# Exact integer codes in a dequantised product, a stacked bias pass, and a new order of work in a two-layer kernel

## The edit

1. fc1 multiplies the codes minus 128, which are exact in f16, by the high and low half of h: two passes instead of three. The column scale is given to ScalarE's silu as its per-partition scale. The f32 weights, their high half (ScalarE) and their low half (GpSimd) are no longer made, and the load of the scales, broadcast over all partitions, becomes four columns of `vecs`.
2. The down bias is one f16 pass over 40 stacked rows: high weights, low weights, zeros, high weights again, against high bias, high bias, zeros, low bias. VectorE makes the stack (three more small operations per batch), and ScalarE casts each chunk of it to f16 (four more).
3. The low halves and the layer-1 norms are divided between VectorE, GpSimd and ScalarE by row: GpSimd takes 20 low halves of 32 instead of 16, and 6 norms of 16 instead of 8.
4. The order of the calls on all engines, the waits that go with it and the table of PSUM banks are new.

```diff
-def build(nc, x, w0, w1s, vecs, q1, q2, s1, s2, b2, gup, down, db, out):
+def build(nc, x, w0, w1s, vecs, q1, q2, s2, b2, gup, down, db, out):
...
+        wrow = sb("wrow", [P, BT, STACK])
+        wrow16 = sb("wrow16", BE, f16)
+        halved16 = hT_lo[0:STACK, :]
...
-        LOWS_BY_POOL = (1, 1, 1, 1, 1, 1, 1, 1, 1, 1, 1, 1, 1, 1, 1, 1)
+        LOWS_BY_POOL = (1, 1, 2, 2, 1, 1, 0, 1, 2, 1, 2, 0, 1, 2, 2, 2)
+        NORMS_BY_POOL = (0, 0, 1, 0, 1, 0, 0, 1, 1, 0, 0, 0, 1, 1, 0, 0)
...
-            def fc1_low():
-                pool.wait_ge(fc1_hi_ready, 1)
-                g.tensor_tensor(fc1_lo[:, :], fc1_w[:, :], fc1_hi[:, :], ALU.subtract).then_inc(fc1_lo_ready, 1)
+            def fc1_integers():
+                pool.wait_ge(ffn1_in, 16)
+                g.tensor_scalar(fc1_int[:, :], q1_sb[:, :], -ZERO_POINT, None, ALU.add).then_inc(fc1_ready, 1)
...
-                g.tensor_scalar(db2[:, :], db_sb[:, :], 2.0, None, ALU.mult).then_inc(l1w_ready, 1)
+                link(g.tensor_scalar(db2[:, :], db_sb[:, :], 2.0, None, ALU.mult))
+                link(g.tensor_copy(db16[:, :], db2[:, :]))
+                g.tensor_tensor(db16[THIRD:STACK, :], db2[THIRD:STACK, :], db16[THIRD:STACK, :], ALU.subtract)\
+                    .then_inc(l1w_ready, 1)
...
-            def fc1_high():
-                act.wait_ge(fc1_ready, 1)
-                a.copy(fc1_hi[:, :], fc1_w[:, :]).then_inc(fc1_hi_ready, 1)
...
                 a.activation(hidden[c][f], FC1_BANK[FB * c + f], ACT.Silu,
+                             scale=vecs_sb[:, S1 + f:S1 + f + 1],
                              bias=vecs_sb[:, FC1B + f:FC1B + f + 1]).then_inc(y_ready, 1)
...
+            def weights_f16(c):
+                act.wait_ge(use_done, use_count("weights", c))
+                a.copy(halved16[:, chunk(c)], USE_BANK["weights", c][0:STACK, :]).then_inc(w16_ready, 1)
...
             wv_high()
             attention_weights_hi()
+            second_norm(0)
             x_hi(0)
-            second_norm(0)
-            fc1_high()
             h_columns(0)
+            k_hi(0)
+            values_hi(0)
+            hidden_rows(0, 0)
+            hidden_rows(0, 1)
+            hidden_rows(0, 2)
+            hidden_rows(0, 3)
             x_hi(1)
             h_columns(1)
...
-                v.tensor_tensor(wrow[:, :, :], first[:, :, :], second[:, :, :], ALU.add).then_inc(w_ready, 1)
+                w, low, again = (wrow[:, :, k:k + EXPERTS] for k in (0, EXPERTS, THIRD))
+                link(v.tensor_tensor(w, first[:, :, :], second[:, :, :], ALU.add))
+                v.tensor_copy(again, w)
+                link(v.tensor_copy(wrow16[:, :, :], w))
+                v.tensor_tensor(low, w, wrow16[:, :, :], ALU.subtract).then_inc(w_ready, 1)
...
             def fc1(c, f, *free):
-                three(FC1_BANK[FB * c + f], fc1_hi[:, w], fc1_lo[:, w], hT_hi[:, chunk(c)],
-                      hT_lo[:, chunk(c)]).then_inc(fc1_done, 1)
+                mm(FC1_BANK[FB * c + f], fc1_int[:, w], hT_hi[:, chunk(c)], start=True, stop=False)
+                mm(FC1_BANK[FB * c + f], fc1_int[:, w], hT_lo[:, chunk(c)], start=False, stop=True)\
+                    .then_inc(fc1_done, 1)
...
             def down_bias(c):
-                mm(SUM_BANK[c], db2[:, :], halved[0:EXPERTS, chunk(c)], start=False, stop=False)
+                pe.wait_ge(w16_ready, c + 1)
+                mm(SUM_BANK[c], db16[:, :], halved16[:, chunk(c)], start=False, stop=False)
...
-            fc1(0, 0, (h32_ready, 1))
-            fc1(0, 1, (xt_lo_ready, 1))
-            h_columns(2, (h32_ready, 2))
+            fc1(0, 0)
+            fc1(0, 1)
+            fc1(0, 2)
+            x_columns(1, (A_lo_ready, 1))
+            fc1(0, 3, (h32_ready, 1))
+            h_columns(1, (xt_lo_ready, 1))
+            fc2(0, (v_lo_ready, 1))
...
-            gate_side(31, (use_act, act_read("out", 1, 0)))
-            down_side(26)
-            fill(("headsum", 1, 1), (glu_ready, 29))
-            turn_back(2, (glu_ready, 30))
-            up_side(29, (gt_ready, 3))
-            up_side(30, (act_ready, 29))
-            down_side(27)
-            up_side(31, (x2_ready, 2))
-            down_side(28)
-            fill(("out", 1, 1), (glu_ready, 31))
+            up_side(31, (gt_ready, 3))
+            gate_side(31, (glu_ready, 29))
+            down_side(27)
+            down_bias(3)
+            down_side(28)
+            turn_back(2, (glu_ready, 30))
             down_side(29)
             down_side(30)
```

More of the change, by code:

```diff
@@ L130, in build @@
         down_sb = sb("down_sb", [P, EXPERTS, P])
-        db_sb = sb("db_sb", [EXPERTS, P])
-        db2 = sb("db2", [EXPERTS, P])
+        db_sb = sb("db_sb", [STACK, P])
+        db2 = sb("db2", [STACK, P])
+        db16 = sb("db16", [STACK, P], f16)
         x1n = xn
@@ L207, in build @@
[L207 to L225, removed]
+        X_BANK = (BANK[1], BANK[0], BANK[2], BANK[1])
@@ new lines, in build @@
+        UP_BANK = (BANK[5], BANK[6], BANK[5], BANK[4], BANK[0], BANK[1], BANK[4], BANK[3], BANK[5], BANK[4],
+            BANK[3], BANK[5], BANK[6], BANK[2], BANK[1], BANK[4], BANK[4], BANK[1], BANK[7], BANK[3], BANK[6],
+            BANK[4], BANK[5], BANK[1], BANK[0], BANK[5], BANK[1], BANK[2], BANK[4], BANK[2], BANK[6], BANK[7])
+        SUM_BANK = (BANK[7], BANK[0], BANK[7], BANK[1])
+        BACK_BANK = (BANK[6], BANK[6], BANK[0], BANK[4], BANK[2])
+        USE_BANK = {("columns", 0): BANK[5], ("columns", 1): BANK[1], ("columns", 2): BANK[6],
+            ("columns", 3): BANK[0], ("router", 0): BANK[1], ("q", 0, 0): BANK[3], ("weights", 0): BANK[5],
+            ("weights", 1): BANK[7], ("v1", 0): BANK[5], ("dk", 0): BANK[6], ("dv", 0): BANK[7],
+            ("headsum", 0, 0): BANK[6], ("router", 1): BANK[4], ("dk", 1): BANK[3], ("dv", 1): BANK[5],
+            ("weights", 2): BANK[1], ("weights", 3): BANK[3], ("q", 0, 1): BANK[2], ("q", 1, 0): BANK[1],
+            ("q", 1, 1): BANK[2], ("headsum", 0, 1): BANK[3], ("headsum", 1, 0): BANK[1],
+            ("headsum", 1, 1): BANK[6], ("v1", 1): BANK[1], ("out", 0, 0): BANK[6], ("out", 0, 1): BANK[1],
+            ("out", 1, 0): BANK[2], ("out", 1, 1): BANK[2]}
@@ new lines, in build @@
+        PE_USES = (("router", 0), ("q", 0, 0), ("weights", 0), ("weights", 1), ("v1", 0), ("dk", 0), ("dv", 0),
+            ("headsum", 0, 0), ("router", 1), ("dk", 1), ("dv", 1), ("weights", 2), ("weights", 3), ("q", 0, 1),
+            ("q", 1, 0), ("q", 1, 1), ("headsum", 0, 1), ("headsum", 1, 0), ("headsum", 1, 1), ("v1", 1),
+            ("out", 0, 0), ("out", 0, 1), ("out", 1, 0), ("out", 1, 1))
+        ACT_READS = (("weights", 0), ("weights", 1), ("v1", 0), ("dk", 0), ("dv", 0), ("dk", 1), ("dv", 1),
+            ("weights", 2), ("weights", 3), ("v1", 1), ("out", 0, 0), ("out", 0, 1), ("out", 1, 0),
@@ L601, in _ @@
             layer1_negated(wneg_lo, w1_lo, 3)
[L602 to L605, removed]
             residual_of_ffn(2)
             residual_of_ffn(3)
+            row_lo(0, 1)
+            row_lo(1, 0)
+            row_lo(2, 0)
+            row_lo(2, 1)
+            row_lo(3, 0)
             residual(0)
-            row_lo(2, 0)
-            row_lo(3, 0)
+            row_lo(3, 1)
             residual(1)
             row_lo(4, 0)
-            row_lo(5, 0)
             residual(2)
+            row_lo(5, 1)
             residual(3)
-            row_lo(6, 0)
+            root(0)
+            expert_high(0)
+            expert_low(0)
+            expert_high(1)
             residual(4)
[L618 to L637, removed]
             expert_low(1)
             expert_high(2)
-            row_lo(13, 0)
+            row_lo(7, 1)
+            residual(5)
             expert_low(2)
             expert_high(3)
+            row_lo(8, 0)
+            row_lo(8, 1)
+            residual(6)
+            row_lo(9, 1)
+            residual(7)
+            expert_low(3)
+            expert_high(4)
+            norm(2)
+            row_lo(10, 0)
+            row_lo(10, 1)
+            root(1)
+            residual(8)
+            norm(4)
+            norm(7)
+            residual(9)
+            expert_low(4)
+            expert_high(5)
+            row_lo(12, 1)
+            row_lo(13, 0)
+            row_lo(13, 1)
             residual(10)
@@ L714, in _ @@
             act.dma_start(vecs_sb[:, :], vecs).then_inc(vecs_in, 16)
-            for dst, src in ((q1_sb[:, :], q1), (s1_sb[:, :], s1.partition_broadcast(P))):
-                act.dma_start(dst, src).then_inc(ffn1_in, 16)
+            act.dma_start(q1_sb[:, :], q1).then_inc(ffn1_in, 16)
             act.wait_ge(scratch_ready, 1)
@@ L1024, in _ @@
             above_bottom(13)
+            read_use("dk", 1)
             below_top(14)
+            above_bottom(14)
+            finish(0)
+            gap_exp(1)
+            read_use("dv", 1)
             below_top(15)
-            above_bottom(14)
             above_bottom(15)
+            gate_tanh(12)
```

(286 more changed lines are left out.)

650 lines of the change are left out of this document (245 added, 405 removed).

## The program it belongs to

```python
def _dequant(q, scales, g):            # fc1_q: 128 x 512, codes 0..31, one scale per column
    w = (q.astype(jnp.float32) - 128.0).reshape(K // g, g, N) * scales[:, None, :]
y = silu(hf @ w1 + fc1_bias)           # w1 = _dequant(fc1_q, fc1_scales, 128)
z = y @ w2 + fc2_bias
return residual + 0.5 * z
```

```python
top_vals, top_idx = jax.lax.top_k(logits, 2)
w = zeros((T, E)).at[arange(T)[:, None], top_idx].set(softmax(top_vals))
act = (clip(up, -7, 7) + 1.0) * glu                     # per expert
down = einsum('tei,eih->teh', act, down_proj) + down_proj_bias
out = einsum('te,teh->th', w, down)
```

## Where the time went without the edit

| | |
|---|---|
| median of 3 executions | 206.04 us (204.35 to 208.24) |
| profiled execution, its own time | 203.63 us |
| its span | 201.9 us |
| granted TensorE clock, mean | 0.996 |
| busy: PE, DVE, ACT, POOL | 178.1, 161.5, 142.1, 130.1 us |
| instructions | 3780 |

### Its profile

One profiled execution on the slowest core, in us unless ns is written; L12 is line 12 of the kernel. 1 busy time (PEld: TensorE's weight loads), 2 busy tenths in 40 slices (PEclk: granted clock), 3 DMA queues, 4 the chain that ended last, 5 costly groups with the idle time before them and its releaser, 6 DMA issues.

```text
span 201.9 us, 3780 instructions
## 1 busy us (share of the span) xinstructions
PE 178.1 (88%) x1170; PEld 103.3 (51%) x1170; DVE 161.5 (80%) x354; ACT 142.1 (70%) x251; POOL 130.1 (64%) x155
## 2 busy tenths in 40 slices
PE   1249989997989999997968999999999999999971
PEld 0126434966775759764845444544444434344430
DVE  0896986069999997698999978988599969959744
ACT  3074789938766796759974797957876998467740
POOL 2492649798651685997756398807570758898930
PEclk9999999999999999999999999999999999999998
DMA  6990000065779466899580624423333243235701
GB/s 156 325 349 7 0 3 0 0 114 95 121 137 164 87 126 122 158 140 171 99 153 6 195 68 121 123 69 93 125 95 113 92 129 99 71 101 140 192 16 55
DMA packets 44180, 22.36 MB, mean 111 GB/s; under 512 B 34776, under 2 KB 39136, under 8 KB 44032
## 3 DMA queue, kind: packets, MB, share of 16 engines
q1 hardware_dynamic: 43584, 21.38, 45.4%
q10 hardware_dynamic: 576, 0.73, 1.4%
HBM read 12.60 MB, written 1.11 MB: 68 GB/s over the span
## 4 chain that ended last, share of the span: by engine, by line
PE 50%; DVE 18%; ACT 11%; issue 6%; DMA 6%; POOL 4%; SPq 2%; POOLq 1%; DVEq 0%; ACTq 0%
PE PAIR L1759 12%; PE PAIR L1628 8%; PE PAIR L1629 8%; PE PAIR L1630 8%; DMA pT_lo<-qk_lo 4%; PE PAIR L1763 2%; PE PAIR L1715 2%; DMA x_sb<-x 2%; ACT probs L780 2%; DVE neg_max L1182 2%; SPq L329 2%; DVE xn L1122 2%; ACT qk_hi L789 2%; PE PAIR L1776 2%; DVE hz L1134 1%
## 5 line engine op out<-in xcount | busy, mean ns | idle before, releaser
L1759 PE MATMUL PAIR<-hT,down_sb 128*128 128x512 f32 x62 | 31.5, 600 | 0.2 <-POOL hT L560 0.2
L560 POOL TENSOR_TENSOR hT<-s_sb,x_sb 128x512 f32<-128x512 f32 x15 | 19.1, 1274 | 17.2 <-PE PAIR L1759 13.9
L552 POOL TENSOR_TENSOR qk_lo<-probs,qk_hi 128x512 f16<-128x512 f32 x16 | 20.3, 1278 | 12.4 <-ACT qk_hi L789 10.9
L1715 PE MATMUL PAIR<-v_hi,pT_hi 128*128 128x128 f16 x128 | 22.1, 219 | 4.2 <-DMA pT_lo<-qk_lo 2.4
L560 POOL TENSOR_TENSOR hT<-yT,gate 128x512 f32<-128x512 f32 x16 | 20.4, 1275 | 8.0 <-PE PAIR L1759 4.0
L807 ACT ACTIVATE PAIR<-gate 128x512 f32<-128x512 f32 x32 | 19.0, 598 | 9.1 <-DVE gate L1271 8.8
L1628 PE MATMUL PAIR<-x1T_hi,gup_hi 128*128 128x512 f16 x64 | 24.2, 379 | 0.9 <-POOL gup_lo L526 0.9
L817 ACT ACTIVATE x_sb<-PAIR,up_room 128x512 f32<-128x512 f32 x32 | 21.3, 681 | 4.3 <-PE PAIR L1630 4.1
L1630 PE MATMUL PAIR<-x1T_hi,gup_lo 128*128 128x512 f16 x64 | 24.3, 379 | 0.0
L1629 PE MATMUL PAIR<-x1T_lo,gup_hi 128*128 128x512 f16 x64 | 24.2, 379 | 0.0
L1271 DVE TENSOR_SCALAR gate<-PAIR,vecs_sb 128x512 f32<-128x512 f32 x32 | 23.3, 743 | 1.0 <-PE PAIR L1630 0.5
(11 more groups left out here) (204 smaller groups left out, 451.0 us busy)
## 6 DMA issues: line engine op xcount, KB each, us to landing
gate<-halved_dram SPq DMA_DIRECT2D x16, 256.0 KB, 3.3
x_sb<-halved_dram SPq DMA_DIRECT2D x16, 256.0 KB, 3.2
x_sb<-x SPq DMA_DIRECT2D x4, 256.0 KB, 5.5
gup_sb<-gup SPq DMA_DIRECT2D x1, 1024.0 KB
out<-hz SPq DMA_DIRECT2D x3, 256.0 KB, 3.6
down_sb<-down SPq DMA_DIRECT2D x1, 512.0 KB
w_sb<-w1s SPq DMA_DIRECT2D x1, 260.0 KB
q_sb<-q ACTq DMA_DIRECT2D x1, 256.0 KB, 4.9
```

The lines of the kernel that those rows point to most:

```text
L560: g.tensor_tensor(actw[:, n % 2, :], act32[n % 4], wb_slots[n % SLOTS], ALU.mult).then_inc(actw_ready, 1)
L1715: ins = mm(O_BANK[t][:, 0:P], l[:, j, at], r[:, vt, :], start=(m == 0 and n == 0), stop=(m == BT - 1 and n == 2))
L1759: mm(SUM_BANK[c], down_sb[:, e, :], actw[:, n % 2, :], start=(e == 0), stop=(e == EXPERTS - 1)).then_inc(down_done, 1)
```

## Timing with the edit

Faster: a run takes 3.3% less time than it did.

| | before | after |
|---|---|---|
| executions | 206.95 us median of 4 (204.35 to 208.24) | 197.98 us median of 4 (197.96 to 200.0) |
| ratio | | 0.967 (95% interval 0.957 to 0.977): faster |
| profiled execution, its span | 203.63, 201.9 us | 200.0, 198.3 us |
| busy PE, DVE, ACT, POOL | 178.1, 161.5, 142.1, 130.1 us | 173.8, 153.4, 145.3, 133.4 us |

The ratio compares means and leaves out executions more than 1.5% above the fastest of the same kernel, here 207.86 and 208.24 us of before, so it puts the gain at some 7 us where the medians differ by 9. The profiled execution of before (203.63 us) is shorter than each of its four timed ones and that of after is the longest of its four, so the two traces differ by only 3.6 us.

What follows compares the result with a forecast made beforehand. Bounds: ScalarE closes the chain ahead of the attention, VectorE limits layer 0's attention, TensorE 110 to 170 us. Terms 3 + 2 + 2 - 1 = 6 us, from 206.0 to 200 us, range 195 to 206.5.

Steps and rivals of the forecast that it cites:

- The two terms of 2 us: The gains forecast for fc1 ahead of the attention and for VectorE in the attention, 2 us each.
- Down bias: TensorE, 110 to 170 us: four down biases go from f32 to one f16 pass, 3 us less.
- Copies for the stack: VectorE's small copies for the stacked weights and ScalarE's four casts: some 1 us lost.
- fc1: Ahead of the attention: 16 f16 passes, ScalarE's cast and GpSimd's subtraction go, so an earlier start, 2 us.
- VectorE's relief: Layer 0's attention: VectorE makes 12 low halves instead of 16, 3.5 us less; GpSimd delays some transposes; 2 us net.
- The prediction's way to the other side: Both low halves on GpSimd, new order's waits: 4 us lost; tail, last gate last: 3; 207 us. Slower 0.09.

## Looking back

### Why the prediction came out right, and which of its terms did not

**The total.** Predicted was 200 us, from 206.0, with a range of 195 to 206.5; measured 197.98, and 198.9 in a later comparison beside 205.09 before. The total was right and one of its four terms was; two were not borne out, one stayed unsettled, and one cause was missing. The two terms of 2 us that didn't come and the 2.4 us of the new order that the sum didn't have nearly cancel, so that the total fits so well is in part luck.

**Down bias, 3 us in a stretch without TensorE idle time: right.** A bias took 1.05 us and takes 0.32. With only the f32 bias put back, the kernel took 201.2 us, 0.984 of before, where the changed kernel has 0.967 and 0.971: 2.6 to 3.4 us by these ratios. The part of the traces behind the last weighted sum of the attention went from 89.5 and 90.1 to 92.8 us. It is the largest single cause of the gain. The Trainium skill, page "FP8 and Floating Point Precision", section "TensorE Precision Notes", says that a true f32 product goes through the array four times. The trace agrees: a down product of 512 columns takes 0.86 us where an f16 pass takes 0.22.

**Copies for the stack, 1 us lost: not settled.** With both arithmetic parts in the old order, the kernel gained 3.1 us (201.18 against 204.33), about what the biases shrank by, so the medians show no loss. Its one trace, of the slowest of five executions, does show some: TensorE waits 1.1 us instead of 0.6 for the weights of the two experts, to which the stack adds three VectorE operations. In the new order no such wait is left, and none of the casts is on the chain. What the copies and casts cost is thus some 0.5 us or nothing as far as the traces show it.

**fc1, 2 us through an earlier start: this step failed.** The prediction sized the 16 removed passes at 0.3 us each, 5 us of TensorE; in a full stream they take 0.22 us, so 3.5 in all. Of this it took 2 us for an earlier start of the attention. But the attention starts later: first exponential at 40.4 and 40.2 us, before 37.8. The new order fills the time ahead of it with ScalarE's casts for the third and fourth chunk and TensorE's transposes and values for them, which before lay inside the attention. And each of the 16 silus grew: with the scale as a second per-partition operand four of them take 2.69 us of the chain, before 2.48. The third fc1 pass put back delays the first exponential by 2.4 to 3.8 us; the last weighted sum stays within the spread of the others (107.6 against 106.6 to 108.8), and the whole kernel takes 0.75 us more, inside the spread too. So an earlier start hardly moves the end of the attention, and fc1's share is some 1 us or nothing.

**VectorE's relief, 2 us: not borne out.** The stretch from 45 to 110 us was read as VectorE's because it was busy for 90% of it, and four low halves fewer were to save 3.5 us there. (By the code it was five, 4.3 us at the same 0.87 each.) Its busy time there fell even more, from 58.8 to 51.2 us, and yet the last weighted sum came at 107.1 and 108.8 us where it had come at 107.5. The waits that took the place are for the DMA transposes of the exponentials' halves: TensorE's for the low ones went from 2.4 to 7.6 us, ScalarE's for the high ones from 1.9 to 8.7 us, and of the chain of waits from 40 to 112 us the transposes hold 41% and 35% in the two traces of the changed kernel, where they held 11% before. So the round of high half, transposes and weighted sum over two shared buffers probably paces the attention now; no run changed that round alone, so this is argued and not shown. Nor is the relief shown to be worth nothing: from its first exponential to its last weighted sum the attention takes 68.4 and 66.9 us where it took 69.7, but it also starts 2.4 us or more later and some of its work now lies ahead of it. With the low halves divided 16 to 16 again the four executions took 195.73 to 201.81 us, which settles nothing.

**What was missing: what the new order gains.** With the removed passes back in place the new order took 201.95 us against 204.33. In the traces it shows as fewer us behind the last weighted sum (92.2 against 94.4): two expert products fewer are left there, 1.3 us, and the wait of 0.6 us for the weights of the two experts is gone. The two products now stand where TensorE waits for transposes, and may be free there. With those two put back behind, the last weighted sum came no earlier (107.0 against 107.1 us), and the rest took 92.6 instead of 90.1 us, in one trace each. The times don't confirm it: 0.973 of before with the two products late, 0.971 without. What of the order gives its 2.4 us stays open.

**The main cause**, then: about 3 us from four f32 bias products turned into single f16 passes, in the stretch where TensorE never idles, and some 2.4 us from the new order, by the kernel that has the order alone; the likely way is that it puts layer-1 products into the idle time of the attention. That 0.967 and not 0.98 came out needs both. Up to 1 us may be fc1's. The prediction's way to the other side was that tiles with both low halves on GpSimd hold back their transposes, 4 us lost. TensorE's waits for the low transposes did grow, from 2.4 to 7.6 us, but not for that reason as far as the traces show it: with the low halves divided evenly they were 9.4 us. With them and the later start of the attention, the last weighted sum came at most 1.3 us later than before (108.8 against 107.5).

### What to carry to other kernels

Count a pass removed from the busiest engine in full where that engine has no idle time (here 3 us of four biases), and not elsewhere (here 16 fc1 passes for 1 us or nothing). When arithmetic and order change together, run the old order once with the new arithmetic and the new order once with the old; here the first gave 3.1 us and the second 2.4. A high busy share (VectorE's 90%) is no proof of a bound: look also at whether the buffers' round trip through the DMA fits in the time. Where an engine must wait for such a round trip, later work of its own brought forward into the wait may cost nothing; whether it does has to be measured over several executions, as the 1.3 us looked for here were less than the spread.

A chain of waits names who released each piece, not what was lost. In the old order with the new arithmetic 19 of 26 us of it moved to ScalarE and VectorE, while TensorE was idle for 0.4 us.

### What the hardware showed that was not expected

**A second per-partition operand makes ScalarE slower.** The silu of 128x512, before with the bias as such an operand, after with bias and scale; the groups of one, and single entries of the timeline of the other:

```profile
L764 ACT ACTIVATE yT<-PAIR,vecs_sb 128x512 f32<-128x512 f32 x4 | 2.7, 683 | 0.1
```

```profile
20.83 0.78 ACT L774 ACTIVATE yT<-PAIR,vecs_sb 128x512 f32<-128x512 f32 x1 [0.42 <-PE PAIR L1702]
30.72 0.79 ACT L774 ACTIVATE x1T_lo<-PAIR,vecs_sb 128x512 f32<-128x512 f32 x1
```

About 0.10 us more in each; back to back the difference is 0.05 us (2.69 against 2.48 for four). The Trainium skill, page "ScalarE: Activation LUTs", section "What ACT_TABLE_LOAD costs", puts each such operand at about 93 ns; the 0.10 us of these rows agrees.

**Behind the longest wait TensorE's clock fell.** In the changed kernel TensorE worked 1.62 us of the 4 from 84 to 88 us, with a wait of 2.46 us for a transpose, and then for 5 us was granted 0.58 and 0.74 of its speed on the mean, that is, a part of the time 1.2 GHz instead of 2.4:

```profile
80.00:84.00 4.00, 4.00 (x55) 3.28 (x53) 4.00 (x8) 3.37 (x7) 3.83 (x4) 1.00 0.72 134
84.00:88.00 4.00, 1.62 (x12) 0.65 (x9) 3.36 (x8) 2.86 (x6) 3.82 (x8) 1.00 1.31 124
88.00:90.50 2.50, 2.42 (x25) 2.46 (x26) 0.00 (x0) 1.14 (x2) 1.96 (x2) 0.58 0.54 120
90.50:93.00 2.50, 2.50 (x15) 1.51 (x14) 2.44 (x3) 0.59 (x2) 2.33 (x3) 0.74 0.53 99
93.00:96.00 3.00, 2.84 (x53) 2.30 (x51) 2.46 (x9) 3.00 (x6) 0.45 (x1) 1.00 0.63 121
```

The weighted sum that ran in it took 2.45 us and another 1.51 (chain of waits):

```profile
75.82 1.51 PE PAIR L1736 x24
...
88.08 2.45 PE PAIR L1736 x24
```

The trace of before has a granted clock of 1.00 all the way from 45 to 170 us. The new order with the removed passes put back has a wait of 2.57 us at the same place, behind which its clock stayed at 1.00; there TensorE worked 2.23 of the 4 us from 84 to 88:

```profile
84.00:88.00 4.00, 2.23 (x23) 1.26 (x20) 3.95 (x9) 3.37 (x8) 3.83 (x8) 1.00 1.30 114
88.00:92.00 4.00, 3.20 (x37) 2.51 (x38) 1.67 (x3) 1.79 (x4) 3.25 (x5) 1.00 0.64 132
```

So the length of the one wait alone doesn't decide it. The other traces with two fc1 passes in the new order all have such a fall in the attention, to a mean of seven or eight tenths in a slice of 5 us. The Trainium skill, page "TensorE: Matmul & The Clock Gate", section "HAM oscillation — how this bites in real kernels", describes waits for DMA between bursts of matmuls that bring the slower clock back; this trace agrees, with one fall that cost that weighted sum 0.9 us.
